# Edge stacks of a windowed attention filled by one wide transfer each, two places for the edge values, and a new order of work on every engine

**Trace summary.** How to read it: one execution, slowest core, us unless ns; L and a number is a source line. 1 busy time by engine, 2 the same in 40 slices (tenths; PEclk the granted TensorE clock), 3 DMA queues, 4 the chain that set the end, 5 groups by cost and what they waited for, 6 DMA issues and landing times.

```text
span 1685.5 us, 54080 instructions
## 1 busy us (share of the span) xinstructions
PE 1537.1 (91%) x19782; PEld 890.5 (53%) x19782; DVE 1449.2 (86%) x2549; ACT 1186.1 (70%) x1865; POOL 1132.3 (67%) x932
## 2 busy tenths in 40 slices
PE   4478999999999999999999999999999999999956
PEld 3134555555555555555555555555555555555533
DVE  5578788999999999999999999999999999999633
ACT  2257687787787787787787787787787787787620
POOL 5367676776767777767677677777777677676510
PEclk8699999999999999999999999999999999999978
DMA  4001221211222112232121231121231121221120
GB/s 121 6 16 42 61 68 36 48 43 43 74 71 45 42 41 45 70 75 45 38 45 44 61 85 44 35 50 42 60 82 45 37 52 38 50 63 38 39 46 25
DMA packets 132035, 84.72 MB, mean 50 GB/s; under 512 B 60798, under 2 KB 104956, under 8 KB 131964
## 3 DMA queue, kind: packets, MB, share of 16 engines
q1 hardware_dynamic: 131964, 83.81, 20.9%
HBM read 18.18 MB, written 1.05 MB: 11 GB/s over the span
## 4 chain that ended last, share of the span: by engine, by line
PE 31%; DVE 20%; issue 11%; SPq 10%; ACT 3%; POOL 2%; DMA 2%; DVEq 1%; ACTq 0%; POOLq 0%
PE px L605 7%; PE po L662 5%; PE px L619 4%; SPq L345 4%; DVE t L900 4%; DVE ss L870 3%; PE px L625 3%; DVE t L885 3%; PE pm L727 2%; PE pm L719 2%; SPq L373 2%; DVE ssum L906 2%; DVE pd L849 2%; SPq L363 2%; DMA pE<-pd 2%
## 5 line engine op out<-in xcount | busy, mean ns | idle before, releaser
L1050 POOL TENSOR_TENSOR t<-t 128x1024 f32<-128x1024 f32 x192 | 453.8, 2363 | 15.8 <-DVE t L900 15.8
L605 PE MATMUL px<-wqkv,xstage 128*128 (+1 forms) x768 | 386.1, 615 | 29.6 <-DVE t L900 25.4
L1057 POOL TENSOR_TENSOR qkr<-t,rn 128x1024 f32<-128x1024 f32 x192 | 361.5, 1905 | 8.4 <-PE px L619 7.9
L1078 POOL TENSOR_TENSOR ex<-ex,rsum 128x1024 f32<-128x1024 f32 x96 | 182.8, 1904 | 248.4 <-DVE rsum L911 248.4
L885 DVE TENSOR_TENSOR t<-px,tab 128x512 f32<-128x512 f32 x384 | 262.9, 685 | 91.7 <-ACT sq L464 48.8
L464 ACT ACTIVATE sq<-px 128x512 f32<-128x512 f32 x384 | 226.8, 591 | 108.5 <-PE px L605 104.4
L900 DVE TENSOR_TENSOR t<-px,tab 128x512 f32<-128x512 f32 x384 | 261.0, 680 | 0.0
L605 PEld LDWEIGHTS px<-wqkv,xstage 128*128 128x128 f32 x768 | 135.9, 191 | 210.8 <-issue 111.1
L619 PE MATMUL px<-ident,qkr 128*128 128x128 f32 x1536 | 218.6, 279 | 19.3 <-DVE t L900 12.6
L507 ACT COPY qT<-px 128x512 f32<-128x512 f32 x192 | 108.0, 587 | 171.6 <-PE px L619 171.4
L619 PEld LDWEIGHTS px<-ident,qkr 128*128 128x128 f32 x1536 | 170.6, 141 | 102.7 <-issue 51.2
(11 more groups left out here) (126 smaller groups left out, 2017.3 us busy)
## 6 DMA issues: line engine op xcount, KB each, us to landing
pT<-pd SPq DMA_DIRECT2D x672, 64.0 KB
wqkv<-in_L_ffn_Wqkv_dram SPq DMA_DIRECT2D x36, 256.0 KB, 3.1
vE<-vb SPq DMA_DIRECT2D x288, 32.0 KB, 1.9
xstage<-xst SPq DMA_DIRECT2D x96, 64.0 KB, 1.9
pE<-pd SPq DMA_DIRECT2D x288, 16.0 KB, 1.9
wo<-in_L_ffn_Wo_dram SPq DMA_DIRECT2D x6, 512.0 KB
w<-in_L_ffn_W_dram SPq DMA_DIRECT2D x6, 341.0 KB, 3.5
x<-in_x_dram SPq DMA_DIRECT2D x4, 256.0 KB, 3.5
```

What stands on the lines that cost most here:

```text
L605: pe.matmul(X[c % 2][:, :], xstage[:, p.u, :], w, start=True, stop=True).then_inc(qk_done, 1)
L1050: pool.tensor_tensor(t1[:, n.u % 2, ks], t1[:, n.u % 2, ks], t2[:, ks], ALU.add)\
L1057: pool.tensor_tensor(qkr[:, k * INNER:(k + 1) * INNER].rearrange("p (a d) -> p a d", d=DH), t1[:, n.u % 2, k * INNER:(k + 1) * INNER].rear ...
```

**Old kernel.**

| what | value |
|---|---|
| time, median of three runs | 1684.41 us (1684.19 to 1688.16) |
| time of the profiled execution | 1687.34 us, span 1685.5 us |
| TensorE (PE) busy | 1537.1 us, 91% of the span |
| VectorE (DVE) busy | 1449.2 us, 86% |
| ScalarE (ACT) busy | 1186.1 us, 70% |
| GpSimd (POOL) busy | 1132.3 us, 67% |
| transfers on the SyncE queue | 131964 packets, 83.81 MB, 20.9% of 16 engines' span |
| packets under 512 B | 60798 |
| chain that ended last, by engine | PE 31%, DVE 20%, issue 11%, SPq 10%, ACT 3%, POOL 2%, DMA 2% |

**Task.**

```python
x = x + tanh(g_xattn) * cross_attention(layernorm(x), ctx)        # 4 x 512 tokens of 128, once
h = layernorm(x)                                                    # then, on h:
for i in range(6):                                                  # DEPTH
    qkv = shift_tokens(h) @ Wqkv[i]                                 # 128 -> 3 x 1024, 16 heads of 64
    q, k = l2norm(q) * q_scale, l2norm(k) * k_scale                 # and rotary tables
    # window of 32 queries sees its own 32 keys and the 32 before them
    sim = einsum('bhwie,bhwje->bhwij', bq, look(bk)) * 8.0; masked; attn = softmax(sim)
    out = einsum('bhwij,bhwje->bhwie', attn, look(bv))
    h = out @ Wo[i] + h
    n = layernorm(shift_tokens(h)) * g + b
    h = (a * gelu(gate)) @ W2[i] + b2 + h   where a, gate = split(n @ W1[i] + b1)   # 341 wide
x = x + tanh(g_ffn) * h
```

**Modification.**

- `pd` becomes `pown` and a zero-padded `pbef` (128 wide for each head, 32 of them filled). One transfer whose source runs start 480 elements apart and are 512 long fills all of `pE`, zeros included, in place of four transfers.
- `vE` is filled by one transfer, with the contraction rows interleaved (partition 4p + k in place of 32k + p), and has two places, taken in turn.
- The seven transfers into `pT` stay; the three of the block before now read 32 of every 128 elements of `pbef`, and they need only the first of the two turns.
- Heads are ordered otherwise in `pT`, `pE` and the output banks, so that `oT` is written with a stride.
- `x1` no longer has a place of its own: it lies in the second weight place, is stored to `out` in the start and read back near the end.
- The order and lags of the stages change on all five engines.

```diff
-        pd = sb("pd", [P, 2, H, WIN])
+        pown = sb("pown", [P, H, WIN])
+        pbef = sb("pbef", [P, H, QW * WIN])
         pT = sb("pT", [P, QW, H, WIN])
         pE = sb("pE", [P, 2, 2, QW, WIN])
-        vE = sb("vE", [P, 2, 2, DH])
+        vE = sb("vE", [P, 2, 2, 2, DH])
...
+        x1 = wqkv[:, 1, 0:NT * D].rearrange("p (t d) -> p t d", d=D)
+        xend = wqkv[:, 0, 0:NT * D].rearrange("p (t d) -> p t d", d=D)
...
+            for b in range(B):
+                sp.wait_ge(x1_set, b + 1)
+                sp.dma_start(out[b].rearrange("(t p) d -> p t d", p=P),
+                             x1[:, b * UN:(b + 1) * UN, :]).then_inc(x1_kept, 16)
...
-                def spread_p(v):
-                    if v == 0:
-                        sp.wait_ge(pT_zero, 2)
-                    sp.wait_ge(pd_set, 2 * (v + 1))
-                    if v >= 1:
-                        sp.wait_ge(weighed, 4 * v)
-                    for w in range(QW):
-                        for before in range(2):
-                            if w - before >= 0:
-                                sp.dma_start(pT[(w - before) * WIN:(w - before + 1) * WIN, w, :, :],
-                                             pd[w * WIN:(w + 1) * WIN, 1 - before, :, :]).then_inc(pT_in, 16)
                 def edges_until(v):
                     return v // UN * (UN - 1) + v % UN
                 def spread_edge(v):
                     if v % UN:
                         if v == 1:
                             sp.wait_ge(pT_zero, 2)
-                        sp.wait_ge(pd_set, 2 * (v + 1))
+                        sp.wait_ge(pd_set, 2 * v + 1)
                         if v > 1:
                             sp.wait_ge(edge_done, 4 * edges_until(v - 1))
-                        heads = pd[0:WIN, 0, :, :].rearrange("p (a b k) i -> p a b k i", a=2, b=2)
-                        for k in range(QW):
-                            sp.dma_start(pE[k * WIN:(k + 1) * WIN, :, :, k, :], heads[:, :, :, k, :]).then_inc(pE_in, 16)
+                        runs = pbef[0:WIN, :, :].rearrange("p h i -> p (h i)")[:, 0:QW * 480]
+                        src = bass.AP(runs.tensor, runs.offset, [list(runs.ap[0]), [480, QW], [1, 512]])
+                        sp.dma_start(pE[:, :, :, :, :].rearrange("p b a k i -> p (b a k i)"), src).then_inc(pE_in, 16)
+                def spread_p(v):
+                    if v == 0:
+                        sp.wait_ge(pT_zero, 2)
+                    sp.wait_ge(pd_set, 2 * v + 1)
+                    if v >= 1:
+                        sp.wait_ge(weighed, 4 * v)
+                    for w in range(1, QW):
+                        sp.dma_start(pT[(w - 1) * WIN:w * WIN, w, :, :],
+                                     pbef[w * WIN:(w + 1) * WIN, :, 0:WIN]).then_inc(pT_in, 16)
+                    sp.wait_ge(pd_set, 2 * (v + 1))
+                    for w in range(QW):
+                        sp.dma_start(pT[w * WIN:(w + 1) * WIN, w, :, :],
+                                     pown[w * WIN:(w + 1) * WIN, :, :]).then_inc(pT_in, 16)
                 def stack_v(v):
-                    if v % UN:
+                    g, u = v // UN, v % UN
+                    if u:
                         sp.wait_ge(v_copied, 2 * v)
-                        sp.wait_ge(weighed, 4 * v)
-                        vals = vb[P - WIN:P, v % UN - 1, :].rearrange("p (b k a d) -> p b k a d", b=2, k=QW, a=2)
-                        for k in range(QW):
-                            sp.dma_start(vE[k * WIN:(k + 1) * WIN, :, :, :], vals[:, :, k, :, :]).then_inc(vE_in, 16)
+                        if g or u == 3:
+                            sp.wait_ge(edge_done, 4 * (edges_until(v - 2) if u == 3 else edges_until(v - 4 if u == 2 else v - 2)))
+                        vals = vb[P - WIN:P, u - 1, :].rearrange("p (k c) -> p k c", k=QW)
+                        sp.dma_start(vE[:, u % 2, :, :, :].rearrange("p b a d -> p (b a d)"), vals).then_inc(vE_in[u % 2], 16)
...
+                    if l == 1 and k == 0:
+                        sp.wait_ge(x1_kept, 16 * B)
+                        sp.wait_ge(xs_norm, 2 * NT)
                     if l < L and 0 <= k < NQ:
                         sp.wait_ge(v_done, 2 * NT * (l - 1) + 2)
                         load_wqkv(l, k)
+                    if l == L and 0 <= k < B:
+                        sp.wait_ge(v_done, 2 * NT * (l - 1) + 2)
+                        sp.dma_start(xend[:, k * UN:(k + 1) * UN, :],
+                                     out[k].rearrange("(t p) d -> p t d", p=P)).then_inc(x1_back, 16)
...
                 do_tile(6, spread_p)
-                do_tile(6, spread_edge)
-                do_tile(5, stack_v)
                 do_tile(0, stage_tile)
+                do_tile(4, stack_v)
+                do_tile(5, spread_edge)
                 do_tile(6, next_wqkv)
-                do_tile(12, next_wo)
-                do_tile(15, next_w1)
+                do_tile(11, next_wo)
+                do_tile(14, next_w1)
                 do_tile(15, next_w2)
...
-                    act.copy(oT[:, 4 * k:4 * k + 4, f.u * P:(f.u + 1) * P],
+                    act.copy(oT[:, k::2, f.u * P:(f.u + 1) * P],
...
-                do_row(at, 12, gelu, 0)
                 do(at, 3, copy_turned, 0)
                 do(at, 3, copy_turned, 1)
                 do(at, 3, copy_turned, 2)
+                do_row(at, 11, scale_xn)
                 do(at, 3, copy_turned, 3)
-                do(at, 3, lay_mask, 0)
-                do_row(at, 12, gelu, 1)
-                do(at, 6, copy_weighed, 0)
+                do(at, 6, copy_weighed, 1)
                 do(at, 3, copy_v, 0)
                 do(at, 3, copy_v, 1)
+                do(at, 3, lay_mask, 0)
+                do(at, 0, square, 0)
                 do(at, 3, lay_mask, 1)
-                do(at, 6, copy_weighed, 1)
-                do(at, 0, square, 0)
-                do_row(at, 11, scale_xn)
-                do_row(at, 12, gelu, 2)
                 do(at, 0, square, 1)
                 do(at, 4, exps)
+                do_row(at, 11, gelu, 0)
                 do(at, 0, square, 2)
+                do(at, 0, square, 3)
+                do_row(at, 12, gelu, 2)
+                do_row(at, 11, gelu, 1)
                 do(at, 1, take_root)
-                do(at, 0, square, 3)
+                do(at, 5, copy_weighed, 0)
...
-                    pe.wait_ge(pE_in, v.g * (16 * QW * (UN - 1)) + 16 * QW * v.u)
-                    pe.wait_ge(vE_in, v.g * (16 * QW * (UN - 1)) + 16 * QW * v.u)
+                    pe.wait_ge(pE_in, v.g * (16 * (UN - 1)) + 16 * v.u)
+                    if v.u % 2:
+                        pe.wait_ge(vE_in[1], v.g * 32 + (16 if v.u == 1 else 32))
+                    else:
+                        pe.wait_ge(vE_in[0], v.g * 16 + 16)
                     wait(pe, oT_set, v.back(1), 2, 2)
                     for i in range(4):
                         par, b = i % 2, i // 2
                         out_ = O[b][64 * par:64 * par + 64, :].rearrange("p (k t) -> p k t", k=QW)[:, :, 0:WIN]
-                        pe.matmul(out_, vE[:, b, par, :], pE[:, par, b, :, :], start=True, stop=True,
+                        pe.matmul(out_, vE[:, v.u % 2, b, par, :], pE[:, b, par, :, :], start=True, stop=True,
                                   skip_group_check=True).then_inc(edge_done, 1)
                 def weigh_half(v, i, hq, first):
-                    par, hp = i % 2, 4 * (i // 2) + hq
+                    par, hp = i % 2, 2 * hq + i // 2
                     ch = slice((2 * hp + par) * DH, (2 * hp + par + 1) * DH)
                     return pe.matmul(O[i // 2][64 * par:64 * par + 64, hq * P:(hq + 1) * P], vb[:, v.u, ch],
-                                     pT[:, :, par * HP + hp, :], start=first and hq == 0, stop=True,
+                                     pT[:, :, 2 * hp + par, :], start=first and hq == 0, stop=True,
                                      skip_group_check=True)
...
+                do_row(at, 12, ffn_gate, 1)
+                do(at, 6, weigh)
+                do(at, 3, turn, 0)
+                do_row(at, 13, ffn_out, 0)
                 do(at, 3, turn, 1)
-                do_row(at, 12, ffn_gate, 1)
-                do_row(at, 10, out_proj, 2)
+                do_row(at, 10, turn_back)
+                do_row(at, 12, ffn_in, 1)
+                do_row(at, 13, ffn_out, 1)
                 do(at, 3, turn, 2)
-                do_row(at, 13, ffn_out, 1)
+                do_row(at, 11, turn_xn)
                 do(at, 3, turn, 3)
-                do_row(at, 12, ffn_in, 1)
-                do_row(at, 10, out_proj, 3)
+                do_row(at, 12, ffn_gate, 2)
+                do_row(at, 13, ffn_out, 2)
                 do(at, 3, project_v, 0)
                 do(at, 3, project_v, 1)
-                do_row(at, 10, turn_back)
-                do_row(at, 13, ffn_out, 2)
-                do_row(at, 12, ffn_gate, 2)
-                do_row(at, 11, turn_xn)
```

(95 more changed lines are left out.)

**Effect.** New time over old: 1.0224, so slower.

The kernel takes 1722.54 us (median, 1719.71 to 1727.57) against 1684.38 us before on the same chips: a ratio of 1.0224, 95% interval 1.0206 to 1.0242. It is slower by 38 us, where 1655 us was forecast.

What follows compares the result with a forecast made beforehand. The prediction took TensorE to bound the kernel in mid-run, with VectorE close behind. From 1684 us it took 22 us for the pipeline and 9 us for the drain, added 2 us for x1, and gave 1655 us, range 1615 to 1692.

Steps and rivals of the forecast that it cites:

- 22 us in the full pipeline: Mid-run loop: new stage order and earlier edge transfers recover nearly half of TensorE's about 50 us idle time, 22 us.
- 9 us in the drain: Drain: TensorE's three waits for pE, 14.4 us together, shrink by 9 us with one issue placed ahead.
- 2 us lost for storing x1 early and reading it back: Start and near the end: stores of x1 and the reads back cost about 2 us.
- the rival: Loop: late 128-byte-piece transfers hold VectorE's next turn 1 us a tile, ending near 1710 us; slower by over 0.3%: 0.18.
- Fewer issues buy little in mid-run: Mid-run: six of fifteen issues removed, 3.8 us of SyncE queue time a tile, buys little directly; no matmul is removed.

**Why the prediction was wrong.**

- **Main cause of the 38 us.** The change made TensorE's program ahead of its hardware loop (19 passes over one row of tiles) 75 instructions shorter, and from its new place the loop's code is fetched again at each of the 18 branches back: 202 instruction packets of 16 KB in place of 40. A pass of the loop took 67.28 us; with the code moved by 74 idle instructions and nothing else changed it took 63.18 us, and the kernel 1648.62 us in place of 1722.54. So the refetching costs 74 us, and the rest of the change wins 36 to 39 us of it back. The kernel before, moved to the same bad place, went from 1687.39 to 1795.52 us. That is shown from both sides, and once more by a run with 128 idle instructions ahead, in which just three passes fetched and just those took 66.7 to 68.5 us instead of some 63.2.
- **How a fetch costs 4.1 us.** Over the 18 passes TensorE idles 70.9 us, and 19.9 us with the code moved: 2.8 us a pass. Some 2.2 us of that lie at the top of the loop's body (19.8 us over nine passes), the rest in shorter gaps at the scores (6.5 us over the same nine). For the same matmuls it is also busy 1140.2 us in place of 1117.4, 1.3 us a pass, as its granted clock falls behind the gap: in one pass the 4.6 us behind it had a mean of 0.66. That happened in twelve of the 18 passes, with a mean clock of 0.97 or 0.98 over the pass; the other six stayed at 1.00. The two parts make the 4.1 us between 67.28 and 63.18. By the Trainium skill, "Runtime: NRT & Kernel Launch", section "Instruction fetch mechanics", a taken branch to a target outside the current window of two blocks waits for a DMA fetch of the target's block. The trace agrees on the wait, with nine packets per branch and TensorE resuming 1.6 to 1.8 us after the second has ended. It does not agree on the window, as the kernel before branched back over nearly seven blocks 18 times without a packet.
- **The step that failed.** The prediction took what bounds the kernel from TensorE's busy time and summed what the stages gain: 22 us in the full pipeline, 9 us in the drain, 2 us lost for storing x1 early and reading it back, so 1655 us. It took for granted that the same number of instructions is delivered at the same cost. That term, 18 x 4.1 = 74 us, was missing, and neither the sum nor the rival had it. The profile before held the sign of it: 40 instruction packets for the whole run and none of them from 700 to 1300 us, a state that a new program need not keep.
- **The sum without that term came close, in part by luck.** With the 74 idle instructions in, so that no pass fetches, the kernel took 1648.62 us against the 1655 of the forecast. The gain of 35 us between the two profiled executions is 13.7 us up to the first branch, 9.0 us in the 18 passes (63.68 to 63.18 us each) and 12.4 us behind them. The forecast put most of it, 22 us, into the full pipeline by recovering half of TensorE's idle time; that time did fall from 19.9 to 11.1 us in 600, but a row had more busy time (588.90 of 600 us at 63.18 us a pass is 62.0 us, against 580.06 of 600 at 63.68, or 61.6), so that a pass won only 0.5 us. What made up for it had no term in the sum: the first product that turns a row's result back begins at 188.92 us in place of 203.49, though the pipeline starts at 58.56 us and 58.24, so the pipeline fills 14.9 us sooner. The stores of x1 in the start cost no more than those 0.3 us. Behind the last branch the waits for transfers into `pE` and `pT` fell from 14.6 to 7.4 us, 7 us of the 9 forecast; another 5 us were gained there outside these waits.
- **"Fewer issues buy little in mid-run" was about right.** With the 74 idle instructions in as well, and the one transfer into `pE` and the one into `vE` cut into four each, so fifteen issues a tile in place of nine, the pass went from 63.18 to 63.52 us, and the whole lost 10 to 14 us, 4 us of them in the drain. It was not nothing: in the kernel before TensorE waited 8.2 us of its 18 passes for `pE`, and in the moved kernel it does not.
- **The feared rival did not happen.** Transfers in 128-byte pieces were to hold VectorE's next turn by 1 us a tile. In the kernel after with its code moved, VectorE's waits over 1070 us of the loop are for ScalarE's squares (28.7 us), its roots (13.8 us) and TensorE's scores (5.2 us); none is for a transfer. The slowdown had the sign of the rival and nothing of its mechanism. The rival's time was also mis-added: 1684 us plus 96 less the 29 that the order was to gain is 1751 us, not 1710.
- **Open.** Which places of a loop are good was not settled. Counted in the built program, a loop that begins 199 or 200 instructions past a multiple of 256 was good for both kernels, 125 or 126 was bad for both, and 253 was good in 15 of 18 passes. Why the clock fell behind some fetches and not behind others is open too, and how order and lags share what the issues do not explain was not tried.

**What to carry to other kernels.**

For a kernel with a long hardware loop, read the instruction packets on the page before any other reason for a change in time: if they rise by the same whole number for each pass, as here by nine, the loop is being fetched again, and the comparison of two orders or transfers says nothing until a few idle instructions ahead of the loop have moved it to a place where they don't. Any edit ahead of the loop can move it, so test the same edit at another place of the code. Cut the span at the loop's branches first: gains outside the loop and a loss inside it, with the same stages in both, point to the loop and not to the stages.

**What was not expected of the hardware.**

- Seventy-four instructions that do nothing made the kernel 74 us faster, and 182 of them made the kernel before 108 us slower.
- A loop of about 1744 instructions, not quite seven packets' worth at 256 to a packet, was fetched again with nine packets or not at all, and at one place of the code this changed from pass to pass: three of 18.
- A late fetch can bring TensorE's granted clock down with it: 0.94 in one gap of 2.4 us, 0.66 on average over the 4.6 us behind it, and 1.00 again. It did so in twelve of 18 passes of the kernel after, and in two of the three that fetched in the run with 128 idle instructions.
- Three transfers into pT that gather 128-byte pieces took 3.46 us to issue in one place and 2.01 us in another of the same trace; in the kernel before, seven of 2 KB runs took 4.36 us. The data packets went from 131964 to 230652, and with the code moved none of PE's or VectorE's listed waits in the loop is for a transfer.
